# Two halves of the heads on separate partitions for the text keys, weights loaded first, text first in the tail

## What was changed

In the loads, the weights of keys and values come before everything else, and the transposed chunk 1 comes before the rows of chunk 0. ScalarE's queue issues the bias row and the identity before the text indices. All tiles are projected with centred weights, so `RAW_TILES` and `mean_rows` are gone; VectorE centres the weights and takes the statistics of chunk 0 ahead of `logits(0)`. In the text tile, heads 0 to 7 lie on partitions 0 to 31 and heads 8 to 15 on partitions 32 to 63, for values, scores, exponential and both sums. In the tail the 8 text rows go first, the transposed low-rank product is made in two column ranges (0 to 127, 128 to 263), and the residual rows of tile 0 are added later.

```diff
-            sp.dma_start(tokw[:], tok_w).then_inc(tok_in, 16)
-            load_cols(0)
             sp.dma_start(kvw[:], kv_w).then_inc(kv_in, 16)
+            sp.dma_start(tokw[:], tok_w).then_inc(tok_in, 16)
+            load_cols(0)
+            load_cols(1)
             load_rows(0)
-            load_cols(1)
             load_rows(1)
...
+            def sum_txt():
+                pool.wait_ge(phi_ready, TURN_OF["k", TXT_TILE] + 1)
+                pool.wait_ge(ksum_ready, POOLED.index(TXT_TILE))
+                for hh in range(KD):
+                    rows = slice(TXT * hh, TXT * (hh + 1))
+                    ins = nc.gpsimd.tensor_tensor(ksum[rows, hh, :, :], ksum[rows, hh, :, :], kphi[rows, slot(TXT_TILE), 0, :, 0:P], ALU.add)
+                ins.then_inc(ksum_ready, 1)
...
-            rstd2(P, slice(0, 2), 1)
-            rstd2(OWN_TXT, slice(2, 3), 2)
+            for t in Y_ORDER:                      # Y_ORDER = [2, 0, 1]
+                r = ROWS2[t]
+                pool.wait_ge(var2_ready, Y_OF[t] + 1)
+                nc.gpsimd.tensor_tensor(rs2[0:r, t:t + 1], ve2[0:r, t:t + 1], mhalf[0:r, 0:1], ALU.pow).then_inc(rstd2_ready, 1)
...
+            def exp_txt():
+                act.wait_ge(scores_done, TURN_OF["k", TXT_TILE] + 1)
+                rows = slice(0, KD * TXT)
+                nc.scalar.activation(kphi[rows, slot(TXT_TILE), 0, :, 0:P], ps[rows, S_BANK:S_BANK + PPH, 0:P], ACT.Exp).then_inc(phi_ready, 1)
...
             add_halves(wkv_sum, wkv_raw, kv_in, wkv_added)
+            text_ids()
+            centre(0)
+            centre(1)
+            image_statistics(0)
             logits(0)
             weights(0)
-            image_statistics(0)
             scales(0)
-            centre(0)
-            centre(1)
             image_statistics(1)
             scaled(0)
-            mean_rows()
+            project(("kv", 0))
+            project(("kv", 1))
             logits(1)
-            project(("kv", 0))
             weights(1)
             scales(1)
-            project(("kv", 1))
...
-            statistics2([0, 1])
-            statistics2([2])
+            for t in Y_ORDER:
+                statistics2(t)
...
-                    for at, w in ((TXT_V, wkv[:, k, D:2 * D]), (TXT_Q, wq[:, k, :]), (TXT_K, wkv[:, k, 0:D])):
+                    for at, w in ((TXT_V, wkv[:, k, D:D + P]), (TXT_V + TXT, wkv[:, k, D + P:2 * D]), (TXT_Q, wq[:, k, :]), (TXT_K, wkv[:, k, 0:D])):
...
+            def score_txt():
+                scores_free(("k", TXT_TILE))
+                pe.wait_ge(copied, evacuated("txt"))
+                for buffer, weights, first in ((qs, orf, True), (qsq, norm, False)):
+                    if not first:
+                        pe.wait_ge(squared, evacuated("txt"))
+                    for hh in range(KD):
+                        for j, rows in enumerate(ROWGROUP):
+                            ins = nc.tensor.matmul(ps[TXT * hh:TXT * (hh + 1), S_BANK + j, 0:P], buffer[rows, hh, TXT_KEYS], weights[rows, :],
+                                                   start=first, stop=not first, tile_position=(BLK * j, BLK * hh), skip_group_check=True)
+                ins.then_inc(scores_done, 1)
...
+            def sums_txt(hh):
+                pe.wait_ge(phi_ready, TURN_OF["k", TXT_TILE] + 1)
+                if hh == 1:
+                    pe.wait_ge(txt_summed, 1)
+                rows = slice(TXT * hh, TXT * (hh + 1))
+                for j in range(PPH):
+                    ins = nc.tensor.matmul(ps[BLK * j:BLK * (j + 1), SUM_BANK, hh * (P + 1):(hh + 1) * (P + 1)], vtxt[rows, BLK * j:BLK * (j + 1)],
+                                           kphi[rows, slot(TXT_TILE), 0, j, :], start=False, stop=False, tile_position=(TXT * hh, BLK * j), skip_group_check=True)
+                ins.then_inc(kv_done if hh == 1 else txt_summed, 1)
...
-            keep_busy(11 * P)
+            keep_busy(10 * P)
             spread_bias()
-            keep_busy(4 * P)
-            hidden(0)
             keep_busy(2 * P)
-            energies(0)
-            project(0)
             pe.wait_ge(warm_set, 1)
             mean_of(wkv_sum, wkv_added, ps[:, MEAN_BANK, 0:2 * D]).then_inc(mean_done, 1)
+            hidden(0)
+            project(0)
+            energies(0)
+            project(1)
             hidden(1)
-            project(1)
+            project(2)
             energies(1)
-            project(2)
             pe.wait_ge(idn_in, 16)
             turn(0)
+            turn(1)
             hidden(2)
-            turn(1)
...
             turn_sums(0, 1)
-            residual(0)
             turn_sums(1, 0)
...
             numerators(0)
-            numerators(1)
+            residual(0)
             pe.wait_ge(u1_centred, KD)
             residual(1)
+            numerators(1)
             pe.wait_ge(kvm_ready, 2)
             residual(2)
...
             project_out(2, 0)
+            project_out(2, 1)
             project_out(0, 1)
             project_out(1, 1)
-            project_out(2, 1)
...
+            turn_y(2)
             turn_y(0)
             turn_y(1)
-            turn_y(2)
-            low_rank(0)
-            low_rank(1)
-            low_rank(2)
-            spread_root(0)
-            spread_root(1)
             spread_root(2)
+            low_rank(FIRST_COLS, p_first, Y_OF[0] + 1)
+            spread_root(0).then_inc(root_done, 1)
+            low_rank(LAST_COLS, p_last, TILES2)
+            spread_root(1).then_inc(root_done, 1)
```

More of the change, by code:

```diff
@@ L38 @@
 NORM_EPS = 1e-5
-RAW_TILES = [0]
 CHUNK_TILES = [[0, 1], [2, 3], [4, 5], [6, 7]]
@@ L53 @@
 TILES2 = len(ROWS2)
+Y_ORDER = [2, 0, 1]
+Y_OF = {t: i for i, t in enumerate(Y_ORDER)}
 TOK_COLS = [("W1", 256), ("b1", 1), ("W2", 1), ("b2", 1)]
@@ L142, in build @@
         wkv_sum = sb("wkv_sum", [P, 2 * D])
-        mean_part = sb("mean_part", [P, 2])
-        mean_row = sb("mean_row", [P, 2 * D])
         wq_sum = sb("wq_sum", [P, D])
@@ L177, in build @@
         tkq = sb("tkq", [P, D])
-        vtxt = sb("vtxt", [P, D])
+        vtxt = sb("vtxt", [P, P])
         ks = sb("ks", [P, 2, KD, CHUNK])
@@ L225, in build @@
         U1_BANK = 2
-        IMG_COLS, TXT_COLS = slice(0, OWN_IMG), slice(OWN_IMG, N2)
-        p_txt, root_txt = ps[:, R_BANK[0], 0:OWN_TXT], ps[:, R_BANK[1], 0:OWN_TXT]
+        FIRST_COLS, LAST_COLS = slice(0, P), slice(P, N2)
+        p_first, p_last = ps[:, P_BANK, FIRST_COLS], ps[:, R_BANK[2], LAST_COLS]
+        root_first, root_last = ps[:, ROOT_BANK, FIRST_COLS], ps[:, R_BANK[0], LAST_COLS]
         ids_in, idn_in, tok_in, row_in, kv_in, txtb_in, orf_in, out_in, qry_in, rest_in = (sem(n) for n in (
@@ L236, in build @@
         bias_done, bias_ready, mean_done, centred = sem("bias_done"), sem("bias_ready"), sem("mean_done"), sem("centred")
-        orf_ready, row_cleared = sem("orf_ready"), sem("row_cleared")
+        orf_ready, row_cleared, txt_summed = sem("orf_ready"), sem("row_cleared"), sem("txt_summed")
         wkv_added, wq_added, u1_added = sem("wkv_added"), sem("wq_added"), sem("u1_added")
@@ L320, in load_rows @@
                 sp.dma_start(xh[:, chunk_cols(c), :], xrow[:, chunk_cols(c), :]).then_inc(x_in[c], 16)
+            sp.dma_start(kvw[:], kv_w).then_inc(kv_in, 16)
             sp.dma_start(tokw[:], tok_w).then_inc(tok_in, 16)
             load_cols(0)
-            sp.dma_start(kvw[:], kv_w).then_inc(kv_in, 16)
+            load_cols(1)
             load_rows(0)
-            load_cols(1)
             load_rows(1)
@@ L407, in _ @@
             sum_k(5)
[L408 to L411, removed]
-            rstd2(P, slice(0, 2), 1)
-            rstd2(OWN_TXT, slice(2, 3), 2)
+            sum_txt()
+            for t in Y_ORDER:
+                r = ROWS2[t]
+                pool.wait_ge(var2_ready, Y_OF[t] + 1)
+                nc.gpsimd.tensor_tensor(rs2[0:r, t:t + 1], ve2[0:r, t:t + 1], mhalf[0:r, 0:1], ALU.pow).then_inc(rstd2_ready, 1)
             for t in range(TILES2):
-                pool.wait_ge(y_copied, t + 1)
+                pool.wait_ge(y_copied, Y_OF[t] + 1)
                 nc.gpsimd.tensor_tensor(yb[:, t, :], y2[:, t, :], b2r, ALU.add).then_inc(yb_ready, 1)
@@ L420, in _ @@
         def _(act):
-            act.dma_start(ids[:], ids_in_dram).then_inc(ids_in, 16)
             act.wait_ge(row_cleared, 1)
@@ L424, in _ @@
             act.dma_start(idn[:], ident).then_inc(idn_in, 16)
+            act.dma_start(ids[:], ids_in_dram).then_inc(ids_in, 16)
             act.wait_ge(warm_set, 1)
@@ L463, in exp_k @@
                     act.wait_ge(pads_set, 1)
-                if RING <= g < TXT_TILE:
+                if g >= RING:
                     act.wait_ge(kv_done, SUM_OF[g - RING] + 1)
@@ L498, in _ @@
             evacuate("q")
-            exp_k(8)
+            exp_txt()
             exp_q(0)
@@ L515, in copy_y @@
             def copy_y(t):
-                act.wait_ge(wo_done, t + 1)
+                act.wait_ge(wo_done, Y_OF[t] + 1)
```

(103 more changed lines are left out.)

## The computation

```python
w = softmax(squeeze(tanh(x @ W1 + b1) @ W2 + b2), axis=1)      # over an axis of size 1
h = (x * w[..., None]).sum(axis=1)                             # (2, 1024, 256)
h = concatenate([h, one_hot(x_txt) @ emb], axis=1)             # (2, 1056, 256)

def phi(t):                                                    # t: (B, 16 heads, L, 16), orf: (64, 16)
    proj = einsum('bhld,md->bhlm', t, orf) / 16 ** 0.25
    return (exp(proj - sum(t * t, -1, keepdims=True) / (2 * sqrt(16))) + 1e-6) / sqrt(64)

n = layernorm(h)
q, k, v = split(n @ Wq.T + bq), split(n @ Wk.T + bk), split(n @ Wv.T + bv)
kv, ksum = einsum('bhlm,bhld->bhmd', phi(k), v), phi(k).sum(axis=2)
o = einsum('bhlm,bhmd->bhld', phi(q), kv) / einsum('bhlm,bhm->bhl', phi(q), ksum)[..., None]
h = h + merge(o) @ Wo.T + bo
f = gelu((layernorm(h) @ U1) @ V1 + b1f)
return h + (f @ U2) @ V2 + b2f
```

## The kernel as it stood

| | |
|---|---|
| time, median of 3 runs | 80.34 us (80.22 to 80.51) |
| the profiled execution's own time | 80.4 us |
| its span (slowest core, number 4) | 78.2 us; the cores 76.3 to 78.2 us |
| granted TensorE clock of the cores | 0.997 to 1.0 |
| busy: PE / DVE / ACT / POOL | 90% / 45% / 38% / 36% of the span |
| chain that ended last, by engine | PE 65%, DMA 14%, DVE 7%, ACT 5%, issue 3% |

### Its profile

How to read it: one execution, slowest core, us unless ns; L and a number is a source line. 1 busy time by engine, 2 the same in 40 slices (tenths; PEclk the granted TensorE clock), 3 DMA queues, 4 the chain that set the end, 5 groups by cost and what they waited for, 6 DMA issues and landing times.

```text
span 78.2 us, 1850 instructions; the slowest of 8 cores (76.3 to 78.2 us)
## 1 busy us (share of the span) xinstructions
PE 70.2 (90%) x754; PEld 47.9 (61%) x754; DVE 35.0 (45%) x119; ACT 29.5 (38%) x56; POOL 27.8 (36%) x38
## 2 busy tenths in 40 slices
PE   4999993899997999999899999989998999979870
PEld 4997740655455858566577465767655577966340
DVE  2300359979853277947342032262017875420260
ACT  0703210301615570607313673554554607419300
POOL 7000001200620014049999999996000000880000
DMA  0869879999982000000000000000000000000004
GB/s 0 183 150 260 69 102 304 263 234 289 411 332 97 0 4 8 0 0 0 0 8 0 0 0 0 8 0 4 8 0 0 0 0 0 8 0 0 0 0 138
DMA packets 2810, 5.64 MB, mean 72 GB/s; under 512 B 457, under 2 KB 1233, under 8 KB 2674
## 3 DMA queue, kind: packets, MB, share of 16 engines
q1 hardware_dynamic: 2464, 5.32, 25.5%
q0 software_dynamic: 48, 0.13, 0.6%
q10 hardware_dynamic: 290, 0.07, 0.4%
HBM read 5.25 MB, written 0.27 MB: 71 GB/s over the span
## 4 chain that ended last, share of the span: by engine, by line
PE 65%; DMA 14%; DVE 7%; ACT 5%; issue 3%; SPq 2%; DVEq 0%
DMA xT<-in_xcol 14%; PE ps L859 14%; PE ps L950 8%; PE ps L955 5%; ACT kphi L469 4%; PE ps L1100 3%; PE ps L1151 3%; PE ps L976 3%; PE ps L820 3%; PE ps L875 3%; PE ps L1147 3%; PE ps L1068 3%; PE ps L1044 2%; PE ps L904 2%; PE ps L963 2%
## 5 line engine op out<-in xcount | busy, mean ns | idle before, releaser
L469 ACT ACTIVATE kphi<-ps 128x1024 f32<-128x1024 f32 (+1 forms) x9 | 9.2, 1026 | 14.4 <-PE ps L955 14.4
L859 PE MATMUL ps<-wkv,xT 128*128 128x512 f32 x28 | 13.6, 606 | 0.0
L362 POOL TENSOR_TENSOR rs<-vw,mhalf 128x2 f32<-128x2 f32 (+1 forms) x5 | 3.4, 670 | 27.8 <-DVE vw L618 27.8
L379 POOL TENSOR_TENSOR ksum<-ksum,kphi 128x1024 f32<-128x1024 f32 (+1 forms) x5 | 11.1, 2229 | 0.6
L642 DVE SCALAR_TENSOR_TENSOR kvt<-ps,sc,bkv 128x512 f32<-128x512 f32 x7 | 5.2, 748 | 7.7 <-PE ps L859 6.6
L801 PE MATMUL ps<-ones 128*128 128x128 f32 x34 | 6.6, 368 | 1.0 <-POOL ones L346 1.0
L801 PEld LDWEIGHTS ps<-ones 128*128 128x128 f32 x34 | 6.4, 280 | 1.5 <-POOL ones L346 1.0
L859 PEld LDWEIGHTS ps<-wkv,xT 128*128 128x128 f32 x28 | 4.9, 190 | 3.8 <-issue 3.5
L950 PE MATMUL ps<-orf,ks 32*128 32x128 f32 x128 | 5.8, 295 | 1.1 <-ACT kphi L469 0.6
L950 PEld LDWEIGHTS ps<-orf,ks 32*128 32x128 f32 x128 | 4.3, 185 | 3.7 <-issue 1.8
L411 POOL TENSOR_TENSOR rs<-ve,mhalf 128x2 f32<-128x2 f32 (+1 forms) x2 | 1.2, 631 | 12.7 <-DVE ve L772 12.7
(11 more groups left out here) (139 smaller groups left out, 115.5 us busy)
## 6 DMA issues: line engine op xcount, KB each, us to landing
restw<-in_rest_w SPq DMA_DIRECT2D x1, 1220.0 KB, 10.2
xT<-in_xcol SPq DMA_DIRECT2D x4, 256.0 KB, 8.9
xh<-in_xrow SPq DMA_DIRECT2D x4, 256.0 KB, 9.1
kvw<-in_kv_w SPq DMA_DIRECT2D x1, 512.0 KB, 6.5
qryw<-in_qry_w SPq DMA_DIRECT2D x1, 384.0 KB, 9.1
outw<-in_out_w SPq DMA_DIRECT2D x1, 384.0 KB, 8.3
out<-res SPq DMA_DIRECT2D x2, 128.0 KB
tokw<-in_tok_w SPq DMA_DIRECT2D x1, 129.5 KB, 2.6
```

What stands on the lines that cost most here:

```text
L362: nc.gpsimd.tensor_tensor(rs[:, cols], vw[:, 1, cols], mhalf[:, cols], ALU.pow).then_inc(rstd_ready, 1)
L379: nc.gpsimd.tensor_tensor(ksum[0:r], a, kphi[0:r, slot(g), :, :, 0:P], ALU.add).then_inc(ksum_ready, 2 if before == 1 else 1)
L469: nc.scalar.activation(by_pair, ps[0:r, S_BANK:S_BANK + PPH, 0:KD * P].rearrange("p j (k m) -> p j k m", k=KD), ACT.Exp).then_inc(phi_read ...
L859: ins = nc.tensor.matmul(ps[:, rotation_bank(e), 0:2 * D], halves(xT_chunk(CHUNK_OF[g]))[:, k, tile_cols(g)], w[:, k, :], start=k == 0, st ...
```

## Timing with the edit

The edit cost 3.5% of the run time.

The changed kernel takes 83.44 us (median of 4 runs, 82.79 to 84.57) against 80.43 us for the kernel before beside it: 1.0349 times as long, 95% interval 1.028 to 1.0419. The change makes the kernel about 2.8 us slower. Single executions of either kernel run longer for a reason that is not the change (in the kernel before, one or two cores then mostly show a clock of 0.976 to 0.979); the ratio leaves them out, so it is not the quotient of the two medians.

The account below looks back on a forecast made before the run. TensorE's list was taken to bound the middle, with waits for loads and VectorE at the start. From 80.34 us, minus 0.35 (start) and 0.2 (text scores), tail zero, gave 79.8 us, range 78.8 to 81.1.

Parts of the forecast that it names:

- what stands ahead of the first projection: At the start: chunk 1's token products begin two microseconds earlier; keys of tiles 0 and 1 ready near 19.7, not 20.2 us.
- The landing of the rows: In the loads: chunk 0's rows swap with transposed chunk 1, so chunk 0's statistics wait until about 13.9 us, not 11.7.
- The length of VectorE's work behind that landing: At the start: statistics, logits, weights, scale and two evictions of 0.74 us, added to 5.8 us.
- the start: From the loads to the second score stage: that stage near 24.35 instead of 24.70 us, minus 0.35 us.
- The scenario for slower: TensorE idle from about 14.4 to 19.7 us, halved clock costing later stages 1.5 us: 81.4 us; slower given 0.28.
- The text part: Text tile: scores minus 0.2 us as two column groups may overlap; exponential and sums nothing.
- The tail: Behind the normalisers: moved residual 0 delays by 0.43 us, merged low-rank products win it back; zero, give or take 0.3.
- The sum: Whole kernel: 80.34 less 0.35 for the start and 0.2 for the text scores, tail zero, gives 79.8 us.

## Review

### Why the prediction was wrong

The prediction was 79.8 us, range 78.8 to 81.1, with slower given 28%; the kernel took 83.44 us, 1.0349 times the time before.

**The main cause.** The change put the 0.5 KB load of the text indices behind the other loads of ScalarE's queue, and in VectorE's program it put the operations on them behind the sum of the weights but ahead of their centring. The indices landed 8.7 us after issue (2.4 us before), VectorE stood idle for 5.06 us, for the last 3.2 us of them on the indices alone, TensorE waited 2.96 us for centred weights on the slowest core, and the granted clock then stood at 0.50 from 12 to 17 us, so that the first four projection products took 3.78 us instead of about 2.0. With that one load issued first again the kernel took 0.9823 of the time before (0.9751 to 0.9895); with the load left late and only the operations on it moved behind the centring, 0.9875 (0.9818 to 0.9931). Either repair turns the loss into a gain. With filler products in the wait and nothing repaired it took 1.0151 times as long (1.0032 to 1.0271), so of the roughly 4.2 us between the changed kernel and the one with the load first (1.0349 against 0.9823), the halved clock is about 1.6 us and the late centring the other 2.7. The intervals leave that split open by about 1.1 us, and the traces of the slowest cores put it nearer to halves (2.5 and 2.6 us).

**The step that failed: what stands ahead of the first projection.** The prediction followed the two bulk loads that trade places (the rows of chunk 0 and the transposed chunk 1) and took the centring as done in time. It never priced the load of the indices or the new place of their conversion, although both were in the change. The rows before told little of it: VectorE's wait for the indices was 1.75 us at the very start and hid in time in which nothing else had landed. The same load issued behind the bias row and the 64 KB identity, with 1.15 MB of bulk loads under way on the other queue, is another thing. The Trainium skill, "DMA: Bandwidth & Descriptors", section "Issuing engines are not separate DMA queues", says that loads from different engines run on the same 16 DMA engines and interleave; by that rule, the trace agrees: issued first on its own queue again, the load still took 3.4 to 5.3 us over the eight cores, with the 512 KB of weights issued beside it, against 2.2 to 2.6 us before, with 129.5 KB beside it. How much of the 8.7 us is owed to the other queue and how much to the identity ahead on its own was not tried apart.

**The landing of the rows.** The prediction had the rows of chunk 0 land at about 13.9 us, by the slot that they traded into. With the index load put first the statistics started at 11.66 us, the moment the rows landed on that core; before, in the earlier slot, they landed at about 11.7 us on the slowest core. On the other seven cores the statistics started between 9.37 and 11.51 us. The loads did not simply trade landing times. The length of VectorE's work behind that landing was right: 5.8 us said, 17.30 - 11.66 = 5.6 us measured. So the start, freed of the wait, gains more than the 0.35 us that was forecast for it: the second score stage stood at 22.75 us on the slowest core against 24.70 us before, and over all eight cores at 21.30 to 22.75 against 22.83 to 24.70 us.

**The scenario for slower.** An idle TensorE with a halved clock behind it was named as the strongest way to slower, at 81.4 us, with 1.5 us for the clock. The mechanism was right. The size was right in order: about 1.6 us by the run with filler products, and in the changed kernel's trace from the first projection to the second score stage 13.9 to 14.3 us on five cores that lost the clock against 12.4 and 12.6 us on the two that kept it, but 15.3 us on the slowest core. The place was not right: it was said to be an empty list between 14.4 and 19.7 us, and was a wait for weights from 9.6 to 12.6 us. In the profiled execution with the indices early there was no such fall on any core. The scenario lacked the wait itself (2.7 us by the times), and so fell short by more than half.

**The text part.** Said: minus 0.2 us for the scores, nothing for exponential and sums. Measured: the scores take 0.60 instead of 1.01 us on TensorE's chain, and the stretch that holds them is 0.40 us shorter with this part and the tail alone changed. From there to the normaliser products it is 8.54 us in either kernel, so nothing for the sums was right. The direction was right, the size was half. The number of products is the same; the two halves of the heads now write to different column groups.

**The tail.** Said: zero, as merged products win back what the moved residual additions cost. Measured: plus 0.7 us. The reordering behind the output projections gained nothing (6.26 against 6.31 us up to the first up-projection). The moved additions cost 0.76 us between normalisers and output projections (3.73 against 2.97 us), not 0.43: they no longer fill a wait for the masked sums, and they now stand between the numerators of the two halves, where TensorE changes twice more between 32-column and full-width products. With them put back in their old places the distance was 2.96 us again. How the 0.76 us divides between the lost filling and the changes of shape was not tried apart. An estimate from the rows: four such additions in a row take 1.06 us, so the two that left the gap are worth 0.53 us, and some 0.2 us is left for the changes of shape.

**The sum.** By the traces the text and tail parts together are 0.3 us to the slow side (44.85 against 44.54 us from the second score stage to the first up-projection, on all eight cores), not 0.2 us to the fast side as the sum had it; with only these two parts changed the time, 1.0018 of before (0.9968 to 1.0067), is no contradiction and no proof. The rest of the loss is at the start, where the second score stage moved from 24.70 to 27.92 us on the slowest core.

### What to carry to other kernels

Price every wait that a change moves, however small its bytes: a 0.5 KB load that is free when it is issued first landed 6 us later here when it was issued behind others, and it costs all that stands behind its waiter in that engine's order. Put the waiter of a late, unneeded value behind the work that others wait for; that alone gave back the full loss here. And before moving small products "out of the way", look whether they stand in a wait now: work in a gap is free, the same work between two dense stages is not (0.76 us here for two products that had cost nothing in the gap).

### What the runs showed of the hardware that was not expected

How little separates a kept clock from a halved one, in one execution of one program. Core 4 stood 2.96 us without a product, after another 0.63 us shortly before, and then ran at 1.2 GHz for 5 us and more. Core 2 stood 1.47 us in the same place and kept 2.4 GHz; its span was 4.6 us shorter in the same execution. The longest single gap did not decide it: core 7 stood 1.84 us and kept the clock; core 1 stood 1.76 us, with 1.10 us of products and another gap of 1.23 us just ahead, and its clock fell to 0.66 in the stretch from 12 to 15 us. In the profiled execution of the kernel before, TensorE stood 1.60 us on the slowest core, and no clock was lost.
